# Loading keys and values in quarters, and the mask's rows in thirds, one piece behind each slot

**Profiler page.** The page is one execution under the profiler, slowest core; times in us unless marked ns, Lnnn a source line. Parts: engine busy times, 40 slices in busy tenths (PEclk is TensorE's granted clock), DMA queues, the critical chain, the costliest instruction groups (busy, mean ns, idle before and its releaser), DMA issues.

```text
span 1461.6 us, 66063 instructions
## 1 busy us (share of the span) xinstructions
PE 1404.7 (96%) x30000; PEld 992.2 (68%) x30000; DVE 1079.4 (74%) x3356; ACT 750.7 (51%) x623; POOL 1243.8 (85%) x434
## 2 busy tenths in 40 slices
PE   6999999999999999999999999999999999999986
PEld 4346667776777777766776776777777777766765
DVE  6657777777777777777787777777777777777730
ACT  2125555555555555555555555555555555555553
POOL 1009999999999999989999898999999999999996
PEclk8989999999999999999999999999999999999999
DMA  9303444444444344444544434354443444444320
GB/s 297 81 33 148 165 162 160 157 158 168 162 168 172 145 172 157 160 170 147 180 150 166 164 146 175 145 187 160 156 166 142 182 161 161 170 165 156 143 79 21
DMA packets 39161, 224.90 MB, mean 154 GB/s; under 512 B 4546, under 2 KB 4578, under 8 KB 26882
## 3 DMA queue, kind: packets, MB, share of 16 engines
q1 hardware_dynamic: 38882, 220.68, 41.5%
HBM read 216.90 MB, written 3.77 MB: 151 GB/s over the span
## 4 chain that ended last, share of the span: by engine, by line
PE 81%; DVE 10%; ACT 6%; issue 1%; DMA 1%; POOL 1%; ACTq 0%; SPq 0%; DVEq 0%; POOLq 0%
PE ps L237 23%; PE ps L292 19%; PE ps L277 17%; DVE masked L338 9%; PE ps L306 6%; PE ps L269 6%; ACT probs L373 6%; PE ps L254 4%; PE ps L670 4%; PE ps L245 1%; POOL sums L425 1%; DMA v<-in_wq_t 0%; DVE probs L578 0%; DVE den_inv L362 0%; PE ps L661 0%
## 5 line engine op out<-in xcount | busy, mean ns | idle before, releaser
L338 DVE CUSTOM_DVE_ANT_0 masked<-ps,mask_tile 112x500 bf16<-112x500 f32 x1536 | 980.0, 674 | 304.9 <-PE ps L237 286.0
L373 ACT ACTIVATE probs<-ps,mask_bias 125x1792 f32<-125x1792 f32 x384 | 673.9, 1755 | 616.6 <-PE ps L277 609.5
L425 POOL TENSOR_TENSOR sums<-sums,probs 125x1792 f32<-125x1792 f32 x191 | 763.1, 3995 | 14.6 <-ACT probs L373 5.7
L425 POOL TENSOR_TENSOR sums<-probs 125x1792 f32<-125x1792 f32 x96 | 383.7, 3997 | 179.5 <-ACT probs L373 177.9
L237 PE MATMUL ps<-kT,qdb 32*112 32x500 bf16 x1536 | 485.5, 413 | 19.6 <-DVE tile_max L338 15.7
L277 PEld LDWEIGHTS ps<-qd,kT 32*125 32x125 f32 x12288 | 423.7, 184 | 1.9 <-issue 0.9
L277 PE MATMUL ps<-qd,kT 32*125 32x112 f32 x12288 | 421.4, 268 | 0.8 <-issue 0.6
L292 PE MATMUL ps<-probs,v 125*32 125x112 f32 x12288 | 373.1, 261 | 2.1 <-issue 1.3
L292 PEld LDWEIGHTS ps<-probs,v 125*32 125x32 f32 x12288 | 298.8, 110 | 70.0 <-issue 46.2
L237 PEld LDWEIGHTS ps<-kT,qdb 32*112 32x112 bf16 x1536 | 161.3, 123 | 217.2 <-DVE tile_max L338 151.2
L269 PE MATMUL ps<-max_rows,ones_row 4*125 4x448 bf16 x1536 | 179.6, 392 | 14.3 <-ACT probs L373 11.1
(11 more groups left out here) (49 smaller groups left out, 256.2 us busy)
## 6 DMA issues: line engine op xcount, KB each, us to landing
kT<-in_kt SPq DMA_DIRECT2D x96, 1000.0 KB, 5.1
v<-in_ctx SPq DMA_DIRECT2D x96, 1000.0 KB
mask_tile<-mask_add SPq DMA_DIRECT2D x32, 328.1 KB, 13.7
x_res<-in_x SPq DMA_DIRECT2D x16, 224.0 KB, 14.3
out<-result SPq DMA_DIRECT2D x16, 224.0 KB, 13.9
probs<-in_x SPq DMA_DIRECT2D x14, 224.0 KB, 9.2
v<-in_wq_t SPq DMA_DIRECT2D x1, 1024.0 KB, 6.1
woutT<-in_wout_t SPq DMA_DIRECT2D x1, 1024.0 KB, 20.6
```

Of the source, the lines that this page charges most:

```text
L338: nc.vector.tensor_tensor_reduce(out=masked[0:PAIR_Q, t % 2, :], in0=bank[0:PAIR_Q, 0:KEYS], in1=mask_tile[0:PAIR_Q, b % 2, KEYS * c:KEYS ...
L373: nc.scalar.activation(probs[0:LANES, k % PROBS], ps[0:LANES, 0:TILES_R, 0:BANK_Q], ACT.Exp, bias=mask_bias[0:LANES, n:n + 1], scale=SCALE ...
L425: nc.gpsimd.tensor_tensor(total, before, probs[0:LANES, slot % PROBS], ALU.add).then_inc(summed, 1)
```

**Old kernel.**

| what | value |
|---|---|
| time, median of 3 runs | 1465.64 us (1461.72 to 1466.05) |
| the profiled execution's span | 1461.6 us |
| TensorE matmuls busy | 1404.7 us, 96% of the span |
| GpSimd busy | 1243.8 us, 85% |
| VectorE busy | 1079.4 us, 74% |
| ScalarE busy | 750.7 us, 51% |
| granted TensorE clock, mean | 0.993 |
| moved by DMA | 224.90 MB, 154 GB/s |

**Reference program.**

```python
# x (32, 56, 512), ctx (32, 1500, 512), mask (32, 1500) bool, Wq, Wout (512, 512)
mu, var = x.mean(-1), x.var(-1)
y = (x - mu) * rsqrt(var + 1e-5) * gamma + beta
Q = split_heads(y @ Wq.T)            # (32, 32 heads, 56, 16)
K = V = split_heads(ctx)             # (32, 32 heads, 1500, 16)
scores = einsum('bhsd,bhtd->bhst', Q, K) * 16 ** -0.5
scores = where(mask[:, None, None, :], scores, -inf)
attn = einsum('bhst,bhtd->bhsd', softmax(scores), V)
out = x + merge_heads(attn) @ Wout.T
```

**Patch.** Each load of a chunk of keys (1000 KB) becomes four loads of 500 keys for one group of 128 columns, with 2000 bytes in a row instead of 8000. Each load of a chunk of values (1000 KB) becomes four loads with 2048 bytes in a row instead of 8192. The load of the mask's rows of a batch becomes three, one for each chunk. Where whole loads began behind every fourth slot, a quarter of keys and a quarter of values now begin behind every slot, and a third of the mask behind slots 1, 4 and 7. The readers wait for the whole chunk, or for all three thirds, as before. The first quarter of a chunk begins at the same slot as the chunk did, the last one three slots later.

```diff
@@ -194,15 +194,20 @@
 
 
 
-        def load_k(sp, b, c):
-            sp.dma_start(kT[:, b % 2, c].rearrange("p g k m -> p (g k m)"), kt[b, c]).then_inc(k_landed[b % 2][c], 16)
-
-        def load_v(sp, b, c):
+        def load_k(sp, b, c, g):
+            sp.dma_start(kT[:, b % 2, c, g].rearrange("p k m -> p (k m)"), kt[b, c, :, KEYS * g:KEYS * (g + 1)]
+                         ).then_inc(k_landed[b % 2][c], 16)
+
+        def wait_keys(pe, b, c):
+            pe.wait_ge(k_landed[b % 2][c], 16 * BLOCKS * (b // 2 + 1))
+
+        def load_v(sp, b, c, k):
             src = ctx[b, KEYS * c:KEYS * (c + 1), :].rearrange("(m k) n -> m k n", k=CHUNK)
-            sp.dma_start(v[0:LANES, c], src).then_inc(v_landed[c], 16)
-
-        def load_mask(sp, b):
-            sp.dma_start(mask_tile[0:PAIR_Q, b % 2, :], mask_add[b:b + 1].broadcast_to([PAIR_Q, CONTEXT])
+            sp.dma_start(v[0:LANES, c, k], src[:, k]).then_inc(v_landed[c], 16)
+
+        def load_mask(sp, b, c):
+            keys = slice(KEYS * c, KEYS * (c + 1))
+            sp.dma_start(mask_tile[0:PAIR_Q, b % 2, keys], mask_add[b:b + 1, keys].broadcast_to([PAIR_Q, KEYS])
                          ).then_inc(mask_tile_landed[b % 2], 16)
 
         def load_residual(sp, d):
@@ -229,7 +234,7 @@
             if t == 0:
                 pe.wait_ge(qdb_ready, b + 1)
             if t % PAIRS == 0:
-                pe.wait_ge(k_landed[b % 2][c], 16 * (b // 2 + 1))
+                wait_keys(pe, b, c)
             bank = ring_bank(pe, unit)
             rows = slice(ROW * r, ROW * (r + 1))
             keys = kT[rows, b % 2, c, g].rearrange("p k m -> p (k m)").bitcast(BF16)
@@ -259,7 +264,7 @@
         def begin_scores(pe, b, k):
 
             if k % CHUNK == 0:
-                pe.wait_ge(k_landed[b % 2][k // CHUNK], 16 * (b // 2 + 1))
+                wait_keys(pe, b, k // CHUNK)
             if k == 0:
                 pe.wait_ge(rows_taken, b + 1)
                 pe.wait_ge(qd_ready, b + 1)
@@ -283,7 +288,7 @@
         def times_values(pe, b, k):
             c = k // CHUNK
             if k % CHUNK == 0:
-                pe.wait_ge(v_landed[c], 16 * (b + 1))
+                pe.wait_ge(v_landed[c], 16 * CHUNK * (b + 1))
             if k == 0:
                 wait_over(pe, heads_taken, b)
             for g in range(BLOCKS):
@@ -333,7 +338,7 @@
         def take_tile(dve, b, t, bank):
             c, j = t // PAIRS, t % TILES_R * BLOCKS + t % PAIRS // TILES_R
             if t == 0:
-                dve.wait_ge(mask_tile_landed[b % 2], 16 * (b // 2 + 1))
+                dve.wait_ge(mask_tile_landed[b % 2], 16 * CHUNKS * (b // 2 + 1))
                 wait_over(dve, neg_ready, b)
             nc.vector.tensor_tensor_reduce(
                 out=masked[0:PAIR_Q, t % 2, :], in0=bank[0:PAIR_Q, 0:KEYS],
@@ -454,50 +459,54 @@
             sp.dma_start(rows_u8[:, :], mask_rows).then_inc(mask_landed, 16)
             sp.dma_start(lanes_u8[0:LANES, :], mask_lanes).then_inc(mask_landed, 16)
             load_x(1)
-            load_k(sp, 0, 0)
+            for g in range(BLOCKS):
+                load_k(sp, 0, 0, g)
             for u in range(2, UNITS):
                 load_x(u)
-            load_k(sp, 0, 1)
-            load_k(sp, 0, 2)
+            for g in range(BLOCKS):
+                load_k(sp, 0, 1, g)
+            for g in range(BLOCKS):
+                load_k(sp, 0, 2, g)
             sp.wait_ge(mask_added, 1)
             sp.dma_start(mask_add, rows_add[:, :]).then_inc(mask_stored, 16)
-            load_k(sp, 1, 0)
+            for g in range(BLOCKS):
+                load_k(sp, 1, 0, g)
             sp.wait_ge(mask_stored, 16)
-            load_mask(sp, 0)
-            load_mask(sp, 1)
-            load_v(sp, 0, 0)
+            for c in range(CHUNKS):
+                load_mask(sp, 0, c)
+            for c in range(CHUNKS):
+                load_mask(sp, 1, c)
+            for k in range(CHUNK):
+                load_v(sp, 0, 0, k)
             sp.dma_start(woutT[:, :, :], wout_t.rearrange("(c p) n -> p c n", p=128)).then_inc(wout_landed, 16)
-            load_k(sp, 1, 1)
-            load_k(sp, 1, 2)
+            for g in range(BLOCKS):
+                load_k(sp, 1, 1, g)
+            for g in range(BLOCKS):
+                load_k(sp, 1, 2, g)
             sp.wait_ge(filled, FILLS)
-            load_v(sp, 0, 1)
-            load_v(sp, 0, 2)
+            for k in range(CHUNK):
+                load_v(sp, 0, 1, k)
+            for k in range(CHUNK):
+                load_v(sp, 0, 2, k)
             for b in range(BATCH):
-                if b > 0:
-                    if b < end:
-                        sp.wait_ge(pv_done, SLOTS * b)
-                        load_k(sp, b + 1, 2)
-                    sp.wait_ge(pv_done, SLOTS * b)
-                    load_v(sp, b, 2)
-                if b < end:
-                    sp.wait_ge(pv_done, SLOTS * b + CHUNK)
-                    if b + 2 < BATCH:
-                        load_k(sp, b + 2, 0)
-                    load_v(sp, b + 1, 0)
-                    if b + 2 < BATCH:
-                        wait_taken(sp, ("tile", b, MAX_TILES - 1))
-                        load_mask(sp, b + 2)
-                if b % 2 == 0:
-                    if b > 2:
-                        store_result(sp, b // 2 - 2)
-                    if b > 0:
+                for k in range(SLOTS):
+                    step = k % CHUNK
+                    wait_over(sp, pv_done, SLOTS * b + k)
+                    if (b, k) >= (0, CHUNK):
+                        of, c = (b + 2, k // CHUNK - 1) if k >= CHUNK else (b + 1, CHUNKS - 1)
+                        if of < BATCH:
+                            load_k(sp, of, c, step)
+                        of, c = (b + 1, k // CHUNK - 1) if k >= CHUNK else (b, CHUNKS - 1)
+                        if of < BATCH:
+                            load_v(sp, of, c, step)
+                    if k in (1, 4, 7) and b + 2 < BATCH:
+                        if k == 1:
+                            wait_taken(sp, ("tile", b, MAX_TILES - 1))
+                        load_mask(sp, b + 2, k // 3)
+                    if k == CHUNK and b % 2 == 0 and b > 0:
+                        if b > 2:
+                            store_result(sp, b // 2 - 2)
                         load_residual(sp, b // 2 - 1)
-                if b + 2 < BATCH:
-                    sp.wait_ge(pv_done, SLOTS * b + 2 * CHUNK)
-                    load_k(sp, b + 2, 1)
-                if b < end:
-                    sp.wait_ge(pv_done, SLOTS * b + 2 * CHUNK)
-                    load_v(sp, b + 1, 1)
             store_result(sp, BATCH // 2 - 2)
             load_residual(sp, BATCH // 2 - 1)
             store_result(sp, BATCH // 2 - 1)
```

**Effect.** New time over old: 0.9967, so close to no change.

| | before | after |
|---|---|---|
| median of 10 runs | 1463.55 us (1460.86 to 1466.95) | 1459.20 us (1458.02 to 1461.03) |
| the profiled execution's span | 1461.6 us | 1457.1 us |

The ratio is 0.9967, with a 95% interval of 0.9956 to 0.9978: faster by 0.33%, some 4.4 us. The runs also lie closer together, within 3.0 us instead of 6.1 us.

The account below looks back on a forecast made before the run. The prediction took TensorE to bound the steady part. It added 0 us for spreading the loads and 0.5 us for the opening to 1465.6 us, giving about 1466 us, range 1459 to 1476.

Parts of the forecast that it names:

- TensorE sets the time in the steady part: Steady part: TensorE is busy 96% of the span, and the chain of waits names it for 81%.
- Spreading a burst over four slots removes nothing from the path, 0 us: Steady part: loads delay nothing on TensorE now, so issuing them spread out saves 0 us.
- The later last quarters and the last mask third are in time: Steady part: last keys' quarter has some 7 us, a whole chunk lands in 5.1; last mask third takes about 4 us.
- The opening costs 0.5 us: Opening: nine more issues of keys, three ahead of rows of x, 1.2 us later at most, partly hidden; counted +0.5 us.
- The way to the slower side: Batches: last mask third or keys' quarter lands over 7 us after issue; 1 us in each of 30 gives 1496; slower 0.18.
- On the faster side: Whole kernel: only noise or a few hidden waits of loads, some 5 us; chance of faster 0.15.
- the starting point: Whole kernel: the time before the change, taken as 1465.6 us, to which the forecast added its terms.

**Why the prediction was wrong.**

**The main cause.** The kernel became faster because loads of 2 MB at once no longer hold up the fetch of TensorE's own instructions. TensorE goes through one block of 256 instructions (16 KB, brought by DMA) in 4.85 us or more. A fetch begins about when TensorE crosses the edge of a block (with the steady loads left out, 0.4 us after it in the median), and the fetched block is needed at the next edge. In the kernel before, with whole chunks of keys and values issued together, it started up to 3.74 us after the edge. Where it then ended too late, TensorE stood still for 0.5 to 0.6 us in the middle of a row of matmuls in three places, each with 0.7 to 0.8 us lost around it in all, and it lost some tenths in other places. In the profiled execution before, 15 of 210 fetches ended more than 4 us after their edge; with the change 5 did, and with the steady loads of keys and values left out none. Where such a fetch came, or at the block behind it, the kernel before lost some 4 of the 4.6 us that separate it in the steady part from the kernel with those loads left out. The times follow: with those loads left out the kernel took 1457.84 us beside 1463.59 us, and with quarters behind every slot 1459.20 us beside 1463.55 us.

**That it lies in the time of issue, not in the size of the pieces,** is shown by the kernel that loads the same quarters and thirds all at once where whole chunks began before: 1463.83 us beside 1463.59 us. That it lies in the steady part is shown by the old opening with the new steady part: 1460.37 us beside 1465.17 us, ratio 0.9961, against 0.9967 for the whole change.

Step by step:

- "TensorE sets the time in the steady part": right. It is 96% busy in both kernels, and 80% of the chain after.
- "Spreading a burst over four slots removes nothing from the path, 0 us": this is the step that failed; it gave back 4.4 us. It was read from windows of 1.85 to 3.7 us, one with TensorE fully busy beside nearly full DMA (3.70 of 3.70 us at a DMA share of 0.97), and from the time of 32 score matmuls (1.03 us, busy DMA or not). Those readings were true and are true after. They ask whether DMA slows an operation. They can't show a stop that comes a few times in 30 batches, for which one needs the length of every batch: 41.96 us as a rule, and 42.47 to 42.98 us in six of them.
- The page before held a trace of it: idle time of TensorE on "issue" ahead of matmuls with values (1.3 us in all; 3 cases, up to 0.6 us, in the list of waits), where the kernel after has none. The prediction names 81%, 10%, 6% and 1% of the chain and passes over the 1% of "issue" beside them.
- "The later last quarters and the last mask third are in time": right. Quarters of keys land 2.9 us after issue, where two slots, some 7 us, were there (a slot is 3.5 us, a twelfth of a batch of 41.96 us, and not 3.6), and the mask thirds 4.4 us, where about 4 was estimated.
- "The opening costs 0.5 us": no cost can be measured. The rows of x behind the first keys were issued 1.66 us later, which is over the 1.2 us given as the most, but batch 2 began at 187.6 us instead of 188.1, and the kernel with the old opening gained as much as the whole change.
- The way to the slower side, 1 us of waiting in each batch for a late piece: it did not occur. No wait for keys, values or the mask stands in the waits after.
- On the faster side the prediction had "noise or a few hidden waits of loads, some 5 us". The size is near, by luck: nothing waited for a load. What TensorE lacked were its own instructions.
- The forecast was 1466 us and the time is 1459.2 us, at the very low end of the range (1459 to 1476). Of the 6.8 us between them some 2.1 lie in the starting point (1465.6 us from three runs, 1463.55 from ten), 4.4 in the step that failed and, by difference, the rest in the opening's 0.5. The forecast was a little slower, and the kernel became a little faster.

**What stays open.** How much may be queued before a fetch is late was not found, nor what holds it back: no run shows whether it waits for packets ahead of it or for something else. I expected that two bursts of 1 MB instead of one of 2 MB would do; with values issued two slots after keys the kernel took 1467.32 us beside 1465.17 us. There the values of one chunk were still moving when the next keys began (keys landed after 7.3 us instead of 5.1). Time without any load is not what helped, either: from 150 to 1400 us no load or store was moving for 16% of the time before, 8% with values two slots later, and 4% in the kernel after, the fastest of the three. Whether long rows, spread as evenly as the quarters, would gain as much is open too: pieces cut by partitions gave 1474.02 us, but they slowed the opening and made VectorE wait for the mask. On why a chunk of values moves at a third of the DMA engines, the Trainium skill, DMA: Bandwidth & Descriptors, section "Why a DMA increments its semaphore by 16 and not by 1", says that a DMA runs on the largest number of engines up to 16 that divides the outer size of its source and of its destination. For 125 lanes that is 5 of 16, 0.31, and the windows of the kernel before show a share of 0.31 to 0.34 behind a burst, when it is mostly values that are left; the trace agrees.

**What to carry to other kernels.**

Where one engine is near 100% busy, measure the length of every iteration, not the mean, and look at the long ones; a stop on "issue" inside a run without semaphores, at a fixed place modulo 256 instructions, was a late block of instructions in every kernel traced here. Large loads can hold up that fetch even if their own landing has much slack. Here it paid to begin them in pieces of 250 KB over the whole iteration; the same pieces begun together gained nothing, and neither did parting a burst of 2 MB in two halves two slots apart.

**What was not expected of the hardware.**

The instruction fetch of TensorE, 1.1% of the DMA engines' time, cost 0.3% of the kernel's: a fetch that otherwise ends 1.5 us after the edge on average (steady loads left out) ended up to 4.85 us after it in the kernel before. With 3 MB at a time instead of 2 MB it ended up to 8.73 us after it, single stops grew to 3.7 us, and the time went from 1463.6 to 1634.1 us, along with a granted clock of 0.937 instead of 0.993 and with late residual rows. In none of the eight kernels traced did TensorE use a block earlier than 1.18 us after its fetch had ended.
